# Self-attention's output projection from fp16 halves, as three fp16 products, in place of fp32 matmuls

## The chip, the cores and the metric

The kernel runs on one core of one Trainium2 chip. Its time is in device microseconds (us), from runs of the whole kernel. The profile is of one more execution, with its own time.

## The reference

A decoder block on x of 16 x 256 tokens x 256 features: self-attention, cross-attention and a quantised feed-forward part, each on a layer norm of x and added to it. The change is in self-attention, whose end is:

```python
a1 = _attn(q, k1, v1, causal=True)
a2 = _attn(q, ks, vs, causal=False)
a3 = _attn(q, kw, vw, causal=True)
g = gate[:, :, None, None, None]
out = g[:, 0] * a1 + g[:, 1] * a2 + g[:, 2] * a3
out = out.transpose(0, 2, 1, 3).reshape(B, T, N_HEAD * V_HEAD)
return out @ w_proj          # [256, 512] @ [512, 256] for each of the 16 rows
```

There are 16 heads with 32 value features each. The keys k1 come from a latent, ks from the 64 tokens with the highest importance, kw from x itself.

## The kernel before

Everything is written out in Python: self-attention is a program of periods c = -1 to 16, one for each of the 16 rows r of the batch (a "row" below), and each period has 16 slots, one for each head h. In slot h TensorE makes one task of a later part (queries, keys, rotated parts, for the same or the next row), the scores of head h, then the smaller steps that PE_STEPS lists for the slot, and in odd slots the values of two heads that lie four and five slots back. Every engine walks through the same slots in the same order, and waits on semaphores (the Signal objects; wait_ge counts per row). Small steps share three PSUM banks in turn: before a step TensorE waits until the last user of its bank has been read (bank_read).

The path of a head: scores (L641), row maxima on VectorE (maxima, L1061 to L1066), exps on ScalarE (L809), the fp16 upper half of the probabilities on ScalarE (L711), the lower half on GpSimd (L876), one transposing DMA for both (L418, on SP's queue), and the products with V (L672 to L675). Each pair of heads is then divided by its sums and added up on VectorE (head_pair, L1075 to L1083, into O). SP's queue also brings queries and keys from st to QK, 12 DMAs for each group of four heads (L430).

The output projection: for each group g of four heads, heads_transposes (L594) turns O into a bank, ScalarE copies it to OT (take, L778, written by the helper at L711), and projection (L603) multiplies OT by w_proj in fp32: 2 tiles of tokens x 4 groups = 8 matmuls with 256 moving columns. VectorE adds the bank to x_residual (L1024), and a DMA stores it. In the slots: heads0 in 9, heads1 in 13 of the row's own period; heads2 in 1, heads3 in 5 and proj in 6 of the next. Slots 2 to 8 also hold the next row's xnT, lat, srow, nT, krope, rank and gate, 9 its selT, 11 to 15 its values. The last row's projection comes when no other work is left.

Most other matmuls of this part are already made by product (L470): left and right are each two fp16 tiles, upper and lower, and three fp16 matmuls stand for one fp32 one. Their weights are loaded as fp32 into rooms, that is into tiles that are free in the beginning (Pr, PH, PT, st), and halved in the period c = -1: ScalarE writes the upper half with the factor WSCALE = 256 (upper_weights, L707), VectorE the lower (lower_weights, L915). HALVED_IN says in which slot. Activations are halved in the same way: a ScalarE copy of the bank to an fp16 tile, then on VectorE the bank less that copy (L993 for xnT, L1002 for nT, L1010 for selT).

Of the kernel before, what the change touches and what calls it, by code (L numbers as in the profile page):

```python
# [16 lines left out]
ALU = mybir.AluOpType  # L17
# [7 lines left out]
P = 128  # L25
ALL = slice(None)
B, T, C = 16, 256, 256
# [81 lines left out]
def self_attention(nc, io, x1_dram, ident, hmax):  # L109
# [4 lines left out]
    with ExitStack() as ctx:  # L114
        def sb(name, shape, dt=F32):
            return ctx.enter_context(nc.sbuf_tensor(name, shape, dt))

        def signal(name, per=1, first=0):
            return Signal(ctx.enter_context(nc.semaphore("s_" + name)), per, first)
# [13 lines left out]
        def both_rows(name, shape):  # L133
# [7 lines left out]
        w_kn = halved("w_kn", [P, GROUPS * P])  # L141
        w_v1 = halved("w_v1", [P, HEADS * VD])
        w_kr = halved("w_kr", [P, CT, 2 * P])
        w_proj = sb("w_proj", [P, GROUPS, C])
        g_lat = sb("g_lat", [P, 1])
        rope_k = sb("rope_k", [P, 2, T])
        rope_q = sb("rope_q", [P, 2, T])
# [48 lines left out]
        oinv = sb("oinv", [P, 4, 3])  # L196
        oscaled = sb("oscaled", [P, 4, 3, VD])
        O = sb("O", [P, 2, TT, GROUP, VD])
        OT = sb("OT", [P, GROUPS, T])

        ps = ctx.enter_context(nc.psum_tensor("ps", [P, 8, 512], F32))
        flat = ps[:, 0:4, :].rearrange("p a b -> p (a b)")

        early = [(ident, "ident"), (w_lat, "w_lat"), (w_imp, "w_imp"), (before, "before"), (g_lat, "g_lat")]
        loads = [(meanw, "meanw"), (uptri, "uptri"), (iota64, "iota64"), (rope_k, "rope_k"), (rope_q, "rope_q"),
                 (maskb, "maskb"), (identb, "identb"), (w_proj, "w_proj")]

        rooms = {"Pr": Pr[:, :, :].rearrange("p a b -> p (a b)"),
                 "PH": PH[:, :, :, :].rearrange("p a b c -> p (a b c)").bitcast(F32),
# [5 lines left out]
        for tile, name, room in ((w_kr, "w_kr", "PT"), (w_win, "w_win", "PH"), (w_kn, "w_kn", "st1"),  # L215
                                 (w_q, "w_q", "st1"), (w_sel, "w_sel", "PT"), (w_v1, "w_v1", "Pr"),
                                 (w_winv, "w_winv", "Pr"), (w_selv, "w_selv", "PT")):
            flat_ = [t[:, :] if len(t.shape) == 2 else t[:, :, :].rearrange("p a b -> p (a b)") for t in tile]
            size, at = flat_[0].shape[1], taken.get(room, 0)
            to_halve.append((name, flat_, rooms[room][:, at:at + size]))  # L220
            taken[room] = at + size
        EARLY = 16 * len(early) + 2
        SETUP = 16 * (len(loads) + len(to_halve)) + 14
        WEIGHTS_NEEDED = {"krope": 1, (0, 0): 2, (0, 1): 3, (0, 2): 4, (0, 3): 5, "value2": 6, "value0": 7, "value4": 8}
        HALVED_IN = {6: (0, 2), 8: (2, 4), 9: (4, 5), 10: (5, 7), 11: (7, 8)}

        s_w = signal("setup", 0)
        s_early = signal("early_setup", 0)
# [45 lines left out]
        s_pv = signal("heads_ps", HEADS)  # L274
        s_oop = signal("head_pair_ops", 3 * HEADS // 2)
        s_oT_ps = signal("headsT_ps", GROUPS, first=1)
        s_oT = signal("headsT", GROUPS)
        s_proj = signal("proj_ps", 1, first=1)
        s_x1 = signal("x1", 1)
        s_out = signal("stored", 16)  # L280
# [37 lines left out]
        def bank_read(eng, r, step):  # L318

            if step == "xnT":  # L320
                s_low.wait_ge(eng, r, 1)
            elif step == "lat":
                s_ms.wait_ge(eng, r, 4)
            elif step == "srow":
                s_rankop.wait_ge(eng, r, 6)
            elif step == "gate":
                s_gexp.wait_ge(eng, r, 1)
            elif step == "nT":
                s_low.wait_ge(eng, r, 2)
            elif step == "krope":  # L330
                s_mul.wait_ge(eng, r, 1)
            elif step == "rank":
                s_rankop.wait_ge(eng, r, 10)
            elif step == "selT":
                s_low.wait_ge(eng, r, 3)
            elif step == "proj":
                s_x1.wait_ge(eng, r, 1)
            elif isinstance(step, str) and step.startswith("heads"):
                s_oT.wait_ge(eng, r, int(step[5:]) + 1)
            elif isinstance(step, str):  # L340
                s_v.wait_ge(eng, r, nth_value(step) + 1)
            else:
                g, n = step
                if n in (0, 2, 3):
                    s_mul.wait_ge(eng, r, nth_product(step) + 1)
                if n in (1, 3):
                    s_copy.wait_ge(eng, r, 3 * g + {1: 1, 3: 3}[n])
# [44 lines left out]
        @block.sync  # L392
        def _(sp):
            prime(sp, *s_group)
            def load(r, tile, sig):
                sp.dma_start(tile[:, :, :], io["x"][bass.ds(r, 1)].rearrange(
                    "o (i p) c -> p (o i) c", p=P)).then_inc(sig.sem, 16)

            load(0, xin, s_x)
            for tile, name in early:  # L400
                dst = tile[:, :] if len(tile.shape) == 2 else tile[:, :, :]
                sp.dma_start(dst, io[name]).then_inc(s_early.sem, 16)
            for name, _, room in to_halve:
                src = io[name]
                sp.dma_start(room, src if len(src.shape) == 2 else src.rearrange("p a b -> p (a b)"))\
                    .then_inc(s_w.sem, 16)
            for tile, name in loads:
                src = io[name]
                dims = len(tile.shape)
                dst = tile[:, :] if dims == 2 else tile[:, :, :] if dims == 3 else tile[:, :, :, :]  # L410
                sp.dma_start(dst, src).then_inc(s_w.sem, 16)

            def transpose(r, h):

                s_pl.wait_ge(sp, r, h + 1)
                s_pv.wait_ge(sp, r, h + 1 - RING)
                n = nth_head(r, h) % RING
                sp.dma_start_transpose(PT[:, n, :, :], halves_of(r, h).rearrange("p a b -> p (a b)"))\  # L418
                    .then_inc(s_pt[n // 2].sem, 16)

            def group(r, g):

                s_s.wait_ge(sp, r, GROUP * (g - 1), 1 if g < 2 else 0)
                s_rot.wait_ge(sp, r, 1 + 3 * (g + 1))
                s_copy.wait_ge(sp, r, 3 * (g + 1))
                for j in range(GROUP):
                    for part in range(PARTS):
                        sp.dma_start(QK[PART * part:PART * (part + 1), g % 2, j, :],  # L430
                                     st[PART * j:PART * (j + 1), g % 2, part, :])\
                            .then_inc(s_group[g % 2].sem, 16)

            def period(c, par, prev, cur, nxt):
                for h in range(HEADS):
                    if h == 0 and cur:
                        group(c, 1)
                    if h == 4 and cur:
                        group(c, 2)
                    if h == 8 and cur:  # L440
                        group(c, 3)
                    if h == 12 and nxt:
                        group(c + 1, 0)
                    if h == 0 and prev:
                        transpose(c - 1, HEADS - 1)
                    if h and cur:
                        transpose(c, h - 1)
                    if h == 8:
                        if prev:
                            s_x1.wait_ge(sp, c - 1, 1)  # L450
                            sp.dma_start(x1_dram[bass.ds(c - 1, 1)].rearrange("o p c -> p (o c)"),
                                         xres[:, :, :].rearrange("p a b -> p (a b)")).then_inc(s_out.sem, 16)
                        if c + 2 < B:

                            s_xn.wait_ge(sp, c + 1, 2)
                            load(c + 2, xin, s_x)
                    if h == 12 and cur:

                        s_out.wait_ge(sp, c, 0)
                        load(c, xres, s_xres)  # L460

            periods(sp, period)
            s_out.wait_all(sp, B)

        @block.tensor
        def _(pe):
# [130 lines left out]

            def projection(r):
                bank = step_bank(r, "proj")
                s_oT.wait_ge(pe, r, GROUPS)  # L600
                for i in range(TT):
                    for g in range(GROUPS):
                        m = pe.matmul(bank[:, i * C:(i + 1) * C], OT[:, g, i * P:(i + 1) * P], w_proj[:, g, :],  # L603
                                      start=(g == 0), stop=(g == GROUPS - 1))
                m.then_inc(s_proj.sem, 1)

            makes = {"xnT": normed_transposes, "lat": latents, "srow": importance, "gate": gate_logits,
# [91 lines left out]
        def _(act):  # L699
# [10 lines left out]
            def copy(out, src, sig, scale=1.0):  # L710
                act.activation(out, src, ACT.Copy, scale=scale).then_inc(sig.sem, 1)  # L711
# [36 lines left out]
            def take(r, par, step):  # L748
# [24 lines left out]
                elif isinstance(step, str) and step.startswith("heads"):  # L773
                    g = int(step[5:])
                    s_oT_ps.wait_ge(act, r, g + 1)
                    if g == 0:
                        s_proj.wait_ge(act, r, 0)
                    copy(OT[:, g, :], bank[:, 0:T], s_oT)  # L778
                elif isinstance(step, str) and step.startswith("value"):
                    k = int(step[5:])  # L780
                    s_v_ps.wait_ge(act, r, nth_value(step) + 1)
# [119 lines left out]
        def _(dve):  # L901
# [87 lines left out]
            def take(r, par, step):  # L989
# [31 lines left out]
                elif step == "proj":  # L1021
                    s_proj.wait_ge(dve, r, 1)
                    s_xres.wait_ge(dve, r, 16)
                    dve.tensor_tensor(xres[:, :, :].rearrange("p a b -> p (a b)"), bank,  # L1024
                                      xres[:, :, :].rearrange("p a b -> p (a b)"), ALU.add).then_inc(s_x1.sem, 1)
                elif isinstance(step, str) and step.startswith("value"):
                    k = int(step[5:])
                    s_vu.wait_ge(dve, r, nth_value(step) + 1)
# [1348 lines left out]
```

## Time and profile before

| | |
|---|---|
| median of 3 runs | 1944.7 us (1940.42 to 1945.72) |
| profiled execution | 1941.41 us, span 1939.6 us |
| granted TensorE clock, mean | 0.907 |
| TensorE busy (matmuls, weight loads) | 83%, 67% of the span |
| VectorE, ScalarE, GpSimd busy | 72%, 67%, 49% |
| projection L603 | 256 records between 162.7 and 1237.2 us |

Self-attention takes the first 1238 us or so, cross-attention and feed-forward the rest. "PE" is TensorE's matmuls and "PEld" its weight loads, "DVE" VectorE, "ACT" ScalarE, "POOL" GpSimd, "SPq" the DMA queue of SyncE. Matmul records overlap: their durations are longer than the distance from one start to the next. An fp32 matmul leaves two records. The releaser in brackets is the last thing that an idle engine waited for.

### The profile page before, as it was taken

How to read it: one execution, taken by the hardware profiler on the slowest of the kernel's cores; microseconds unless marked ns; L12 is line 12 of the kernel's file. 1: busy time of each engine (PE TensorE's matmuls, PEld its weight loads, DVE VectorE, ACT ScalarE, POOL GpSimd, SP SyncE). 2: the span in 40 equal slices, each digit the busy share in tenths (PEclk: the TensorE clock that was granted, in tenths of full speed). 3: DMA queues.
4: the chain of work that ended last, by engine and by line, in shares of the span. 5: the costliest groups of instructions: out<-in, count | busy, mean ns of one | idle time of the engine just before them, and what ended most of it. 6: DMA issues, size and time to landing. Idle time of an engine off the chain costs nothing. (4 is left out here: it accounts for less than half of the span.)

```text
span 1939.6 us, 50082 instructions
## 1 busy us (share of the span) xinstructions
PE 1603.9 (83%) x18478; PEld 1303.8 (67%) x18478; DVE 1397.0 (72%) x3320; ACT 1302.0 (67%) x3234; POOL 947.8 (49%) x711
## 2 busy tenths in 40 slices
PE   3899999999999999999999998468788739960039
PEld 2678778778778778778778776357667628850038
DVE  4777777777777777777777775367777745659876
ACT  3677877877877877877877876256666625569443
POOL 0466666666666666656666665245555410014530
PEclk7999999999999999999999998669888869985569
DMA  4598899988989988988998989445565533330434
GB/s 171 118 192 183 180 188 184 185 181 187 180 189 183 185 185 182 187 185 182 181 188 183 186 176 192 139 79 121 123 136 105 124 86 114 130 125 0 148 125 128
DMA packets 636633, 301.41 MB, mean 155 GB/s; under 512 B 579968, under 2 KB 593280, under 8 KB 636032
## 3 DMA queue, kind: packets, MB, share of 16 engines
q1 hardware_dynamic: 636416, 298.51, 69.7%
q8 instruction: 137, 2.24, 0.5%
q14 instruction: 80, 0.66, 0.1%
HBM read 46.49 MB, written 29.36 MB: 39 GB/s over the span
## 5 line engine op out<-in xcount | busy, mean ns | idle before, releaser
L876 POOL TENSOR_TENSOR PH<-Pr,PH 128x896 f16<-128x896 f32 x256 | 483.2, 1888 | 117.1 <-ACT PH L711 117.1
L809 ACT ACTIVATE Pr<-ps,nmax 128x256 f32<-128x256 f32 (+2 forms) x1536 | 451.8, 403 | 117.0 <-DVE nmax L1066 116.5
L641 PE MATMUL ps<-QK 96*128 96x128 f32 (+2 forms) x2048 | 500.5, 372 | 3.5 <-ACT Pr L809 2.3
L856 POOL TENSOR_TENSOR st<-rot 128x512 f32<-128x512 f32 (+1 forms) x208 | 211.6, 1018 | 371.0 <-DVE rot L986 371.0
L641 PEld LDWEIGHTS ps<-QK 96*128 96x128 f32 x2048 | 292.1, 193 | 84.1 <-issue 72.0
L711 ACT ACTIVATE PH<-Pr 128x896 f16<-128x896 f32 x256 | 243.3, 950 | 26.4 <-DMA PT<-PH 11.2
L1061 DVE TENSOR_REDUCE nmax<-ps 128x2 f32<-128x512 f32 x256 | 175.2, 684 | 66.8 <-PE ps L641 66.4
L641 PE MATMUL ps<-maskb,identb 128*128 128x128 bf16 x1024 | 184.8, 221 | 0.0
L672 PE MATMUL ps<-V_upper,PT 128*128 128x33 f16 x2048 | 168.7, 178 | 15.8 <-DMA PT<-PH 15.6
L672 PEld LDWEIGHTS ps<-V_upper,PT 128*128 128x128 f16 x2048 | 162.2, 97 | 24.1 <-issue 19.3
L2084 PE MATMUL ps<-wdT_upper,oq_upper 128*128 128x256 f16 x192 | 53.0, 276 | 143.2 <-DVE oq_lower L2278 143.2
L675 PE MATMUL ps<-V_upper,PT 128*128 128x33 f16 x2048 | 168.4, 178 | 0.0
L673 PE MATMUL ps<-V_lower,PT 128*128 128x32 f16 x2048 | 168.3, 177 | 0.0
L673 PEld LDWEIGHTS ps<-V_lower,PT 128*128 128x128 f16 x2048 | 158.2, 96 | 5.3
L675 PEld LDWEIGHTS ps<-V_upper,PT 128*128 128x128 f16 x2048 | 157.9, 96 | 0.0
L641 PEld LDWEIGHTS ps<-maskb,identb 128*128 128x128 bf16 x1024 | 101.2, 99 | 65.3 <-issue 48.8
L2117 ACT ACTIVATE q<-G,inv 128x768 int16 (+1 forms) x96 | 88.7, 933 | 82.0 <-DVE G L2254 29.0
L1030 DVE SCALAR_TENSOR_TENSOR V_lower<-ps,gate,V_upper 128x512 f16<-128x512 f32 (+1 forms) x96 | 71.8, 748 | 83.2 <-ACT V_upper L787 82.9
L1678 POOL TENSOR_TENSOR PH<-Pf,PH 128x1280 f16<-128x1280 f32 x32 | 83.6, 2613 | 91.9 <-ACT PH L1521 91.9
L2084 PEld LDWEIGHTS ps<-wdT_upper,oq_upper 128*128 128x128 f16 x192 | 19.1, 99 | 145.9 <-DVE oq_lower L2278 143.5
L474 PE MATMUL ps<-xnT_upper,w_win_lower 128*128 128x256 f16 x384 | 106.5, 277 | 0.0
L473 PE MATMUL ps<-xnT_lower,w_win_upper 128*128 128x256 f16 x384 | 106.4, 277 | 0.0
(299 smaller groups left out, 4759.1 us busy)
## 6 DMA issues: line engine op xcount, KB each, us to landing
QK<-st SPq DMA_DIRECT2D x768, 104.0 KB, 2.2
u_scratch<-ubuf SPq DMA_DIRECT2D x16, 768.0 KB, 3.5
ubuf<-u_scratch SPq DMA_DIRECT2D x16, 768.0 KB, 4.3
PT<-PH SPq DMA_TRANSPOSE x288, 4.1
xin<-in_x SPq DMA_DIRECT2D x16, 256.0 KB, 3.2
x_residual<-in_x SPq DMA_DIRECT2D x16, 256.0 KB, 3.4
x_scratch<-x_residual SPq DMA_DIRECT2D x16, 256.0 KB, 2.8
x<-x_scratch SPq DMA_DIRECT2D x16, 256.0 KB, 3.2
```

Source lines behind the costliest of these rows:

```text
L473: pe.matmul(out, left[0], right[1], start=False, stop=False)
L474: return pe.matmul(out, left[1], right[0], start=False, stop=stop)
L641: return pe.matmul(out, left, right, start=start, stop=stop, skip_group_check=True)
L672: pe.matmul(to, up, VU[par][:, tile, h, :], start=first, stop=False, skip_group_check=True)
L673: pe.matmul(to[:, 0:VD], up, VL[par][:, tile, h, :], start=False, stop=False, skip_group_check=True)
L675: m = pe.matmul(to, low, VU[par][:, tile, h, :], start=False, stop=n == len(pieces) - 1, skip_group_check=True)
L711: act.activation(out, src, ACT.Copy, scale=scale).then_inc(sig.sem, 1)
L809: m = act.activation(Pr[:, h % 2, to:to + width], S[:, 64 + at:64 + at + width], ACT.Exp, bias=nmax[:, h % 2, c:c + 1])
L856: pool.tensor_tensor(out, rot1[:, k % 2, :, 0:width], rot2[:, k % 2, :, 0:width], ALU.add)\
L876: pool.tensor_tensor(both[:, 1, :], Pr[:, h % 2, :], both[:, 0, :], ALU.subtract)\
L1061: dve.tensor_reduce(m[:, 0:2], both(S1, T, T + KEEP), AX.X, ALU.max, negate=True)\
L2117: act.activation(out, src, ACT.Copy, scale=inv[:, stage:stage + 1]).then_inc(sig.sem, 1)
```

## The change

OT and w_proj become pairs of fp16 tiles, with the same space in all. W_proj is no longer among the plain loads: it comes in two pieces of 2 x 256 columns, into free places of PH and PT, and both are halved in slot 12 of the period c = -1. ScalarE's copy of the transposed heads writes OT's upper half; a new step of VectorE, one for each group, writes the lower half, and signals s_oTl, for which the projection and the next user of the bank wait. The projection calls product. VectorE's addition divides by WSCALE on the way.

```diff
-        w_proj = sb("w_proj", [P, GROUPS, C])
+        w_proj = halved("w_proj", [P, GROUPS, C])
-        OT = sb("OT", [P, GROUPS, T])
+        OT = halved("OT", [P, GROUPS, T])
-                 (maskb, "maskb"), (identb, "identb"), (w_proj, "w_proj")]
+                 (maskb, "maskb"), (identb, "identb")]
+        for n, room in ((0, "PH"), (1, "PT")):
+            flat_ = [t[:, 2 * n:2 * n + 2, :].rearrange("p a b -> p (a b)") for t in w_proj]
+            to_halve.append(("w_proj_%d" % n, flat_, rooms[room][:, taken[room]:taken[room] + 2 * C]))
-        HALVED_IN = {6: (0, 2), 8: (2, 4), 9: (4, 5), 10: (5, 7), 11: (7, 8)}
+        HALVED_IN = {6: (0, 2), 8: (2, 4), 9: (4, 5), 10: (5, 7), 11: (7, 8), 12: (8, 10)}
-        s_oT = signal("headsT", GROUPS)
+        s_oT = signal("headsT_upper", GROUPS)
+        s_oTl = signal("headsT_lower", GROUPS)
...
-                s_oT.wait_ge(eng, r, int(step[5:]) + 1)
+                s_oTl.wait_ge(eng, r, int(step[5:]) + 1)
...
             def projection(r):
                 bank = step_bank(r, "proj")
-                s_oT.wait_ge(pe, r, GROUPS)
+                s_oTl.wait_ge(pe, r, GROUPS)
                 for i in range(TT):
                     for g in range(GROUPS):
-                        m = pe.matmul(bank[:, i * C:(i + 1) * C], OT[:, g, i * P:(i + 1) * P], w_proj[:, g, :],
-                                      start=(g == 0), stop=(g == GROUPS - 1))
+                        m = product(bank[:, i * C:(i + 1) * C], cut(OT, ALL, g, slice(i * P, (i + 1) * P)),
+                                    cut(w_proj, ALL, g, ALL), start=(g == 0), stop=(g == GROUPS - 1))
...
-                    copy(OT[:, g, :], bank[:, 0:T], s_oT)
+                    copy(OT[0][:, g, :], bank[:, 0:T], s_oT)
...
-                    dve.tensor_tensor(xres[:, :, :].rearrange("p a b -> p (a b)"), bank,
-                                      xres[:, :, :].rearrange("p a b -> p (a b)"), ALU.add).then_inc(s_x1.sem, 1)
+                    dve.scalar_tensor_tensor(xres[:, :, :].rearrange("p a b -> p (a b)"), bank, 1.0 / WSCALE,
+                                             xres[:, :, :].rearrange("p a b -> p (a b)"), ALU.mult, ALU.add)\
+                        .then_inc(s_x1.sem, 1)
+                elif isinstance(step, str) and step.startswith("heads"):
+                    g = int(step[5:])
+                    s_oT.wait_ge(dve, r, g + 1)
+                    dve.tensor_tensor(OT[1][:, g, :], bank[:, 0:T], OT[0][:, g, :], ALU.subtract)\
+                        .then_inc(s_oTl.sem, 1)
```

VectorE's new step is in the branch of its slot loop that comes after the maxima of the slot.

## Rows read from the trace of the kernel before

**Rows 1.** Windows: busy us (records) of PE, PEld, DVE, ACT, POOL, granted clock, DMA share, GB/s.

```profile
800.00:900.00 100.00, 98.35 (x1204) 80.11 (x1203) 77.96 (x219) 78.78 (x218) 62.94 (x44) 1.00 0.89 182
```

**Rows 2.** Waits of TensorE, 200 to 1200 us: total us, times, longest.

```profile
PE ps L481 <- ACT xn L711: 17.2, 13, 1.4
PE ps L672 <- DMA PT<-PH: 3.8, 6, 2.0
```

**Rows 3.** Timeline of TensorE around two projections: start us, us, what, idle before.

```profile
816.40 3.67 PE L603 MATMUL ps<-w_proj,OT 128*128 128x256 f32 x16
819.90 0.38 PE L511 MATMUL ps<-ident,nlat 128*128 128x128 f32 x2
...
1180.18 3.67 PE L603 MATMUL ps<-w_proj,OT 128*128 128x256 f32 x16
```

**Rows 4.** Timelines of ScalarE, VectorE and TensorE, slots 9 to 2.

```profile
834.80 0.39 ACT L711 ACTIVATE OT<-ps 128x256 f32<-128x256 f32 x1
...
835.49 0.49 DVE L1010 SCALAR_TENSOR_TENSOR selT_lower<-ps,selT_upper 128x128 f16<-128x128 f32 x2 [1.61 <-ACT selT_upper L711]
...
839.76 1.76 ACT L809 ACTIVATE Pr<-ps,nmax 128x256 f32<-128x256 f32 x6 [1.67 <-DVE nmax L1066]
...
852.33 0.75 DVE L1030 SCALAR_TENSOR_TENSOR V_lower<-ps,gate,V_upper 128x512 f16<-128x512 f32 x1 [1.43 <-ACT V_upper L787]
...
872.34 0.63 PE L481 MATMUL ps<-ident,xn 128*128 128x128 f32 x4 [1.41 <-ACT xn L711]
...
875.84 0.69 DVE L993 SCALAR_TENSOR_TENSOR xnT_lower<-ps,xnT_upper 128x512 f16<-128x512 f32 x1 [1.84 <-ACT xnT_upper L711]
```

**Rows 5.** Timeline of ScalarE in slots 5 and 6, and VectorE's first maximum of slot 7.

```profile
814.34 0.39 ACT L711 ACTIVATE OT<-ps 128x256 f32<-128x256 f32 x1
...
820.32 0.48 ACT L711 ACTIVATE nT_upper<-ps,g_lat 128x256 f16<-128x256 f32 x1 [2.96 <-PE ps L511]
...
823.12 0.69 DVE L1061 TENSOR_REDUCE nmax<-ps 128x2 f32<-128x512 f32 x1 [0.48 <-PE ps L641]
```

**Rows 6.** TensorE: nine fp16 products of slot 4 and the step behind; its weight loads by line.

```profile
805.83 0.27 PE L472 MATMUL ps<-xnT_upper,w_win_upper 128*128 128x256 f16 x1
...
806.81 0.92 PE L641 MATMUL ps<-QK 96*128 96x448 f32 x2
...
L474 PEld LDWEIGHTS ps<-xnT_upper,w_win_lower 128*128 128x128 f16 x34 | 3.3, 97 | 0.4
```

**Rows 7.** Groups by line, VectorE, 800 to 900 us: busy, mean ns, idle before.

```profile
L1002 DVE SCALAR_TENSOR_TENSOR nT_lower<-ps,g_lat,nT_upper 128x256 f16<-128x256 f32 x2 | 1.0, 484 | 0.1
```

**Rows 8.** Timeline of VectorE in slots 5 and 6.

```profile
814.10 0.22 DVE L1075 RECIPROCAL oinv<-ps 128x12 f32<-128x12 f32 x1
...
817.65 0.28 DVE L1066 TENSOR_REDUCE nmax<-ps 128x2 f32<-128x128 f32 x1
820.11 0.69 DVE L1024 TENSOR_TENSOR x_residual<-ps,x_residual 128x512 f32<-128x512 f32 x1 [2.18 <-PE ps L603]
```

**Rows 9.** SP's queue, TensorE's values in slot 7, and the page's time to landing.

```profile
818.16 8.98 SPq L418 DMA_TRANSPOSE PT<-PH  x4
...
824.82 0.18 PE L672 MATMUL ps<-V_upper,PT 128*128 128x33 f16 x1
...
PT<-PH SPq DMA_TRANSPOSE x288, 4.1
```

**Rows 10.** The last row's projection: timelines, and windows as in rows 1.

```profile
1231.24 6.33 PE L603 MATMUL ps<-w_proj,OT 128*128 128x256 f32 x16 [0.57 <-ACT OT L711]
...
1232.00:1234.00 2.00, 2.00 (x7) 1.55 (x6) 0.00 (x0) 0.00 (x0) 0.00 (x0) 0.50 0.00 0
```

**Rows 11.** The start: timelines of ScalarE and VectorE.

```profile
25.08 0.63 ACT L707 ACTIVATE w_kr_upper<-PT 128x512 f16<-128x512 f32 x1 [4.53 <-DMA w_proj<-in_w_proj]
...
59.73 0.74 DVE L1030 SCALAR_TENSOR_TENSOR V_lower<-ps,gate,V_upper 128x512 f16<-128x512 f32 x1
62.10 0.75 DVE L1030 SCALAR_TENSOR_TENSOR V_lower<-ps,gate,V_upper 128x512 f16<-128x512 f32 x1 [1.63 <-ACT V_upper L787]
```

More of the change, by code:

```diff
@@ L221, in self_attention @@
             taken[room] = at + size
+        for n, room in ((0, "PH"), (1, "PT")):
+            flat_ = [t[:, 2 * n:2 * n + 2, :].rearrange("p a b -> p (a b)") for t in w_proj]
+            to_halve.append(("w_proj_%d" % n, flat_, rooms[room][:, taken[room]:taken[room] + 2 * C]))
         EARLY = 16 * len(early) + 2
         SETUP = 16 * (len(loads) + len(to_halve)) + 14
-        WEIGHTS_NEEDED = {"krope": 1, (0, 0): 2, (0, 1): 3, (0, 2): 4, (0, 3): 5, "value2": 6, "value0": 7, "value4": 8}
-        HALVED_IN = {6: (0, 2), 8: (2, 4), 9: (4, 5), 10: (5, 7), 11: (7, 8)}
+        WEIGHTS_NEEDED = {"krope": 1, (0, 0): 2, (0, 1): 3, (0, 2): 4, (0, 3): 5, "value2": 6, "value0": 7, "value4": 8, "proj": 10}
+        HALVED_IN = {6: (0, 2), 8: (2, 4), 9: (4, 5), 10: (5, 7), 11: (7, 8), 12: (8, 10)}
         s_w = signal("setup", 0)
@@ L403, in _ @@
             for name, _, room in to_halve:
-                src = io[name]
+                src = io["w_proj"][:, 2 * int(name[-1]):2 * int(name[-1]) + 2, :] if name[:-2] == "w_proj" else io[name]
                 sp.dma_start(room, src if len(src.shape) == 2 else src.rearrange("p a b -> p (a b)"))\
```

## Prediction, made before the changed kernel was built or run

> **What bounds the kernel now.** The windows view first: in a stretch of 100 us in the middle of self-attention TensorE is busy 98.35 us, at a granted clock of 1.00, with VectorE and ScalarE at 78 and 79 us and the DMA engines at 0.89 [rows 1]. Such a busy share can be made of overlapping records, so I read the waits of TensorE next. In 1000 us it waited 17.2 us for ScalarE's xn, once in each of 13 rows, and 3.8 us for the transposing DMAs [rows 2]. So a row of the batch (72.76 us, from the tenth to the fifteenth projection, 816.40 to 1180.18, five rows [rows 3]) belongs to TensorE except for some 1.3 us. That wait tells that there is a second chain nearly as long, and its place decides what a shorter matmul is worth. I followed it back in the timelines of one row. TensorE waits 1.41 us at 872.34 for xn; from slot 8 to slot 1 ScalarE and VectorE release each other in turn, for example ScalarE's exps for VectorE's maxima at 839.76, and VectorE's selT_lower at 835.49 for ScalarE's copy [rows 4]. The start of that alternation is VectorE at 823.12, which waits 0.48 us for TensorE's scores of slot 7 [rows 5]. From slot 2 to slot 7 TensorE sets the time, from slot 7 to slot 2 of the next row ScalarE and VectorE do. The projection is in slot 6, in TensorE's own part.
>
> **The change part by part.**
>
> *The products.* The projection starts at 816.40 and the next step (L511) at 819.90 [rows 3]: 3.50 us for 16 fp32 records (each of the 8 matmuls has two), 0.219 us each. The duration column (0.38) overlaps; starts are what counts. An fp16 product over 256 columns with a full weight load ahead of each is in the trace in the same form: L472 at 805.83, and nine such records until 806.81, so 0.109 us each [rows 6]. Three products for each of 8 matmuls are 24 x 0.109 = 2.62 us. Saved: 3.50 - 2.62 = 0.88 us a row, on TensorE, in its own part. Fifteen projections (rows 0 to 14) lie beside the next row's work.
>
> An fp16 weight load takes 97 ns [rows 6]. If loads came due, 24 x (0.097 + 0.109) = 4.94 us would be 1.44 us more than 3.50. The nine records of rows 6 run at 0.109 with a load before each, so I take them as hidden; 4.94 stays as a rival. The Trainium skill has a rule on the side of that rival: in TensorE: Matmul & The Clock Gate, section The mechanism, a weight load overlaps a running matmul only when the two use different row groups, and here all use the full array. By it the change would be a loss; the trace disagrees, with 0.109 us from start to start.
>
> *The subtraction.* VectorE gets one operation for each of four groups: 128x256, fp32 PSUM and fp16 in, fp16 out. Nearest is L1002, the same shape, at 0.48 us [rows 7]. The ends of such records overlap the next operation's start, so I estimate 0.40 of the engine's time. ScalarE's copy to OT stays and writes fp16. The new wait (s_oT on VectorE) stands behind maxima of the slot; queued behind it are the head pair, the products and the maxima of the next slot. By slot:
> - heads3, slot 5: the maxima end near 814.10, where the head pair (L1075) starts; OT is copied at 814.34 + 0.39 = 814.73 [rows 5, 8]. VectorE stands still some 0.6 and works 0.4: late by 1.0 us. Maxima of slot 6 end at 817.93, then 818.9; ScalarE takes them after its nT copy, which waits for TensorE until 820.32 and ends at 820.80, and with the change 0.88 earlier, at 819.9 [rows 5, 8]. That leaves 1.0 us: free. TensorE comes to the projection at 816.40, the lower half is there at 815.2: free.
> - heads2, slot 1: the same pattern, as late or a little less (I estimate 0.85), but at its end VectorE waits 1.84 us for xnT_upper [rows 4]: free.
> - heads1, slot 13: VectorE waits 1.43 us for ScalarE's V_upper, which comes after OT in its queue [rows 4]: free.
> - heads0, slot 9: VectorE waits there for selT_upper (835.47), and OT is finished at 834.80 + 0.39 = 835.19 [rows 4]. The subtraction fills 835.2 to 835.6: 0.1 us late, and this lies on the alternation. 0.1 us a row. Bounds: 0, and 0.4, if it starts only with selT_upper.
>
> So a row wins 0.88 - 0.10 = 0.78 us, 15 rows 11.7. The bank that heads hold is freed 0.5 us later; its next user is the third step after it (nT at 819.90 for heads3 [rows 3]): free.
>
> *DMA and queues.* QK and PT keep their transfers. The queue issues four transposes from 818.16, the first (head 3) lands about 4.1 later, near 822.3; values of heads 2 and 3 start at 824.82 [rows 9], then at 823.9. Cover 1.6 us of 2.5. SP loses no time otherwise.
>
> *The last row.* Its projection stands alone: 1231.24 for 6.33 us, at a granted clock of 0.50 for most of it (1.2 GHz) [rows 10]. Fp16 at that clock: twice 0.109 x 24 = 5.2, against 6.33, so 1.1 less; the subtraction now stands in the chain, 0.4 and a hand-over of 0.05 to 0.1. Net -0.6 us.
>
> *The addition to x_residual* becomes scalar_tensor_tensor over the same 512 columns. L993 is one with the same operands at 0.69 [rows 4]; the present one has 0.69 [rows 8]: zero.
>
> *The start.* W_proj comes in two pieces, 512 KB as before, one issue more (0.5 us) among 17; ScalarE waits 4.53 us for the last load before its first conversion [rows 11]. Bandwidth, not issue, seems to end that wait: zero, bounds -0.5 and +0.5. In slot 12 ahead of row 0 ScalarE converts 2 x 128x512 (0.63 each [rows 11]) while TensorE makes the next values, for which it has to wait anyway. VectorE, done at about 60.4 with V_lower of value0, makes two lower halves: 2 x 0.69 (the time of an operation over 512 columns, L993 [rows 4]) end at 61.8, before the 62.10 until which it waits 1.63 us for V_upper [rows 11]. Beside a GpSimd operation one may stretch; I take 0.2 and keep 0 to 1.5 us.
>
> **Sum.** -11.7 - 0.6 + 0.2 = -12.1 us. Against the profiled execution (1941.4 us, span 1939.6) 1929.3; against the median of the runs, 1944.7, which is 3.3 above the profiled one, 1932.6. I say 1932. All bounds together: saving 15 x 0.48 = 7.2 less 1.5 + 0.5, so about 5, to 13.2 + 0.6 + 0.5, so about 14.
>
> **The rivals.**
> - *The ScalarE/VectorE chain runs through the whole row.* Then TensorE's 0.88 becomes a longer wait at xn, and the 0.1 of heads0 remains: 15 x 0.1 - 0.6 + 0.2 = +1, 1945. For it: the wait of 1.3 us exists in all 13 rows [rows 2]. Against it: from 816.4 to 820.3 ScalarE idles 2.96 us for TensorE's nT, VectorE 2.18 for the projection [rows 5, 8]; both shift with TensorE. Chance 0.10.
> - *The new wait on VectorE lands on the path.* Slots 5 and 1 make VectorE 1.0 and 0.85 late, with 1.0 us of cover in slot 5 and at most the 1.84 in slot 1. Once the cover is used up (the wait or the subtraction 0.9 longer, or the same late step going through GpSimd's rotation to the transposes), up to 1.95 a row is on the path: 15 x (1.95 - 0.88) = +16, 1961. Slower begins where more than 0.88 a row is lost. Chance 0.05.
> - *Weight loads come due:* (1.44 + 0.1) x 15 = +23, 1968. Chance 0.02.
> - *Transposes come late:* the saving shrinks where values wait for a DMA (6 waits in 1000 us now [rows 2]). Each row may give back up to 0.88; half of it makes 1938. Chance 0.08, with part of the saving left.
>
> **How the numbers follow.** Forecast 0.75, 1932, its own range 1927 to 1940 (the bounds above against both 1941.4 and 1944.7). With the late transposes that holds 0.83. The range for 8 in 10 is 1926 to 1942: a little more at both ends for bounds that may be drawn too tight; above it lie the two slow rivals, 0.07, and most of the first, 0.10. About 0.3% (6 us) is what a measurement of this kernel can tell from no change. Faster by more: the forecast and half of the late transposes, less its upper edge, 0.80. Within: 0.13. Slower: 0.07.
>
> **What would show it.** L472 to L474 with w_proj: 24 records in about 2.6 us; from the projection's first record in one row to the next 71.9 us in place of 72.76; xn's wait still 1.3 to 1.5 us (2.2 would be the first rival). VectorE: a new wait of about 0.5 us for OT in slots 1 and 5, none of TensorE's for OT_lower but in the last row. Wrong would be: more idle of TensorE before L641, L672 or w_proj's products, or products further apart than 0.11 us.

## The result, and the profile after

| | before | after |
|---|---|---|
| median, six runs each, taken together | 1945.2 us | 1935.1 us (1932.6 to 1936.7) |
| ratio, 95% interval | | 0.995 (0.9936 to 0.9964), so 7.0 to 12.4 us less |
| profiled execution, its span | 1941.4, 1939.6 us | 1932.6, 1930.8 us |
| granted TensorE clock, mean | 0.907 | 0.906 |

The forecast was 1932 us (1926 to 1942), faster by more than 0.3% with a chance of 0.8. The measured median is 3 us above it and 0.5% below the kernel before.

The projection after, TensorE's timeline (start, us, what): its first and its last record, and the next step, where [rows 3] had 816.40 and 819.90.

```profile
812.31 0.27 PE L476 MATMUL ps<-w_proj_upper,OT_upper 128*128 128x256 f16 x1
812.42 0.27 PE L477 MATMUL ps<-w_proj_lower,OT_upper 128*128 128x256 f16 x1
...
814.82 0.27 PE L478 MATMUL ps<-w_proj_upper,OT_lower 128*128 128x256 f16 x1
814.93 0.38 PE L515 MATMUL ps<-ident,nlat 128*128 128x128 f32 x2
```

24 records, 0.109 us apart, 2.62 us from 812.31 to 814.93, against 3.50. That is the forecast size to the hundredth.

VectorE's timeline of slots 5 to 7, then of slot 9 (in brackets the idle time ahead and its releaser), beside [rows 8] and [rows 4].

```profile
810.68 0.42 DVE L1034 TENSOR_TENSOR OT_lower<-ps,OT_upper 128x256 f16<-128x256 f32 x1 [0.58 <-ACT OT_upper L715]
811.02 0.22 DVE L1085 RECIPROCAL oinv<-ps 128x12 f32<-128x12 f32 x1
...
814.58 0.28 DVE L1076 TENSOR_REDUCE nmax<-ps 128x2 f32<-128x128 f32 x1
815.13 0.69 DVE L1028 SCALAR_TENSOR_TENSOR x_residual<-ps,x_residual 128x512 f32<-128x512 f32 x1 [0.27 <-PE ps L478]
...
818.15 0.69 DVE L1071 TENSOR_REDUCE nmax<-ps 128x2 f32<-128x512 f32 x1 [0.49 <-PE ps L645]
...
830.25 0.42 DVE L1034 TENSOR_TENSOR OT_lower<-ps,OT_upper 128x256 f16<-128x256 f32 x1 [1.34 <-ACT OT_upper L715]
830.59 0.48 DVE L1014 SCALAR_TENSOR_TENSOR selT_lower<-ps,selT_upper 128x128 f16<-128x128 f32 x2
```

The subtraction stands in slot 5 with a wait of 0.58 us and takes 0.34 of the engine (810.68 to 811.02). VectorE's wait for the projection, 2.18 us before, is down to 0.27: nearly all of the cover in slots 5 and 6 is used, but not quite. The wait for slot 7's scores is the 0.48 of [rows 5] again, and the addition to x_residual takes 0.69 as before.

ScalarE in slot 6, and TensorE's waits between 200 and 1190 us (total us, times, longest), beside [rows 5] and [rows 2].

```profile
815.35 0.47 ACT L715 ACTIVATE nT_upper<-ps,g_lat 128x256 f16<-128x256 f32 x1 [2.06 <-PE ps L515]
```

```profile
PE ps L485 <- ACT xn L715: 18.1, 13, 1.4
PE ps L676 <- DMA PT<-PH: 3.8, 5, 2.2
PE ps L645 <- ACT Pr L813: 2.2, 6, 0.6
```

ScalarE's idle time ahead of nT_upper was 2.96 and is 2.06: as much shorter as the projection, so ScalarE moved up with TensorE. Xn's wait stays at 1.4, and the transposes are waited for no more than before.

*The row.* It is read from one addition to x_residual to the next. VectorE, before and then after:

```profile
239.69 0.69 DVE L1024 TENSOR_TENSOR x_residual<-ps,x_residual 128x512 f32<-128x512 f32 x1 [2.17 <-PE ps L603]
312.01 0.69 DVE L1024 TENSOR_TENSOR x_residual<-ps,x_residual 128x512 f32<-128x512 f32 x1 [2.17 <-PE ps L603]
```

```profile
815.13 0.69 DVE L1028 SCALAR_TENSOR_TENSOR x_residual<-ps,x_residual 128x512 f32<-128x512 f32 x1 [0.27 <-PE ps L478]
886.66 0.69 DVE L1028 SCALAR_TENSOR_TENSOR x_residual<-ps,x_residual 128x512 f32<-128x512 f32 x1 [0.28 <-PE ps L478]
```

72.32 and 71.53 us. Five of the 14 rows of the kernel before lie within 0.02 of the first, five of after within 0.02 of the second; the others are up to 1.3 us longer. That repeating, shortest length is called the undisturbed row below (in every kernel the third shortest; in some kernels one row, or two, is shorter still). It fell by 0.80 us, the mean of the 14 rows by 0.85 (72.67 to 71.82).

### The profile page after: what moved, and what is told of

The parts are those of the page before. It is cut to its first block and busy times, and to the rows that moved or that the text cites. A ratio compares the mean times of both kernels' runs of the same rounds, so it can differ in the third digit from the quotient of the medians.

```text
span 1930.8 us, 50407 instructions
## 1 busy us (share of the span) xinstructions
PE 1588.5 (82%) x18606; PEld 1291.9 (67%) x18606; DVE 1422.0 (74%) x3386; ACT 1304.5 (68%) x3236; POOL 946.3 (49%) x711
```

## The experiments

All but the first are edits of the changed kernel. In the table "behind" is the span less the start of the last addition to x_residual, that is, stages whose code is the same everywhere. The ratios have their interval in brackets; the kernel before had medians of 1946.2 to 1946.4 beside them.

| kernel | median us | ratio | undisturbed row | last x_residual | behind |
|---|---|---|---|---|---|
| before | 1945.2 | | 72.33 | 1237.61 | 702.0 |
| before_again | 1949.7, one run | | 72.37 | 1242.57 | 705.3 |
| after | 1935.1 | 0.995 (0.9936 to 0.9964) | 71.52 | 1223.88 | 706.9 |
| after_again | 1936.2, one run | | 71.52 | 1231.67 | 702.7 |
| one_product | 1928.3 | 0.9909 (0.9889 to 0.9929) | 70.53 | 1218.92 | 709.7 |
| no_subtraction | 1930.9 | 0.9927 (0.9907 to 0.9946) | 71.43 | 1225.38 | 701.8 |
| six_products | 1971.9 | 1.0127 (1.0108 to 1.0145) | 74.10 | 1264.67 | 705.7 |
| slot9_twice | 1937.1 | 0.9947 (0.9931 to 0.9964) | 71.81 | 1232.02 | 705.3 |
| slots1_5_twice | 1932.4 | 0.9943 (0.9921 to 0.9964) | 71.53 | 1226.47 | 701.4 |
| nope_last | 1937.4 | 0.9946 (0.9933 to 0.996) | 72.02 | 1234.02 | 708.9 |
| xn_second | 1936.1 | 0.9963 (0.9946 to 0.9979) | 71.53 | 1228.92 | 705.1 |
| xn_first | 1940.0 | 0.9977 (0.9961 to 0.9993) | 71.78 | 1234.08 | 702.3 |
| slot13_only | 1936.4 | 0.996 (0.994 to 0.998) | 71.48 | 1227.61 | 705.3 |
| xn_second_slot13 | 1935.3 | 0.9953 (0.994 to 0.9967) | 71.47 | 1227.37 | 705.0 |

The undisturbed row repeats to 0.04 us between the two profiles of before and to 0.01 between those of after, while the whole times of one kernel spread by 4 to 13 us. The experiments are therefore judged by the row first. It tells what a row costs when nothing else disturbs it; the whole time goes by the mean of the rows, which is 0.2 to 0.7 us longer.

### What the two profiles alone can't tell: spread

> The kernel before once more, for a second profile. It asks how much of two differences between the profiles of before and after is only the spread from one execution to the next: row 0 (69.94 us before and 71.14 after, from its start to the next row's) and the stages behind self-attention, which gave back 4.9 of the 13.75 us though none of their code differs. If this is spread, the second profile of before differs from the first by about as much in these places: row 0 by 1 us, the stages behind self-attention by 3 to 5 us. If it belongs to the change, both profiles of before agree to within some tenths in each.

> The changed kernel once more, for a second profile. Spread: row 0 and the stages behind self-attention differ from the first profile of after by 1 us and by 3 to 5 us. Part of the change: the same 71.1 us for row 0, the same 4 to 5 us given back behind self-attention, and again loads that end 0.4 us later and 0.2 us of a stretched operation at the start.

Behind self-attention the same code took 702.0 and 705.3 us before, 706.9 and 702.7 after, and 701.4 to 709.7 over all 14 profiles. What looked like 4.9 us given back is this spread. The first addition to x_residual was at 166.45 and 169.48 before, at 167.38 and 168.82 after: spread as well. The time from ScalarE's first conversion to TensorE's transposes of xn is 51.12 and 51.13 before and 51.31 and 51.30 after, 0.18 more. In five more profiles with the same code up to there it is 50.96 to 51.31, so the 0.18 can't be told from spread. One thing that is new there is seen in VectorE's timeline, here with the one operation of GpSimd that lies beside (after):

```profile
60.82 1.38 DVE L919 SCALAR_TENSOR_TENSOR w_proj_lower<-PH,w_proj_upper 128x512 f16<-128x512 f32 x1
62.12 0.68 DVE L919 SCALAR_TENSOR_TENSOR w_proj_lower<-PT,w_proj_upper 128x512 f16<-128x512 f32 x1
62.72 0.74 DVE L1040 SCALAR_TENSOR_TENSOR V_lower<-ps,gate,V_upper 128x512 f16<-128x512 f32 x1
```

```profile
60.38 1.26 POOL L860 TENSOR_TENSOR st<-rot 128x512 f32<-128x512 f32 x1 [4.24 <-DVE rot L990]
```

Of two equal operations the first takes 1.38 us. V_lower, which waited 1.63 us for ScalarE in [rows 11], has no wait left and starts 0.20 later, counted from ScalarE's first conversion (62.72 - 25.50 against 62.10 - 25.08). That the stretch causes the whole 0.20 is not shown: in no_subtraction the operation takes 1.38 us as well, and V_lower starts at 62.59 - 25.72 = 36.87, 0.15 earlier than the 37.02 of before.

### Whose time is the projection's?

```diff
# one_product
-                        m = product(bank[:, i * C:(i + 1) * C], cut(OT, ALL, g, slice(i * P, (i + 1) * P)),
-                                    cut(w_proj, ALL, g, ALL), start=(g == 0), stop=(g == GROUPS - 1))
+                        m = pe.matmul(bank[:, i * C:(i + 1) * C], OT[0][:, g, i * P:(i + 1) * P],
+                                      w_proj[0][:, g, :], start=(g == 0), stop=(g == GROUPS - 1))
# six_products
+                        for k in range(2):
-                        m = product(..., start=(g == 0), stop=(g == GROUPS - 1))
+                            m = product(..., start=(g == 0 and k == 0), stop=(g == GROUPS - 1 and k == 1))
```

> From the changed kernel: the projection makes each of its 24 products twice, so its output is doubled. If the records cost 0.109 us each and stand in TensorE's own part, a row gets 24 x 0.109 = 2.62 us longer (71.5 to 74.1), the last row 3 to 5 us at the clock of that place: 15 x 2.62 + 4 = 43, about 1979 us, and the wait for xn stays at 1.4 us. If another chain ran through slot 6, it would hide part of it: with ScalarE and VectorE as the bound of the whole row, the row would grow by 2.62 less the 1.4 that TensorE waits for xn, 1.2 us, about 1957 us, and the wait for xn would be gone.

> From the changed kernel: the projection makes only the product of the two upper halves, 8 records in place of 24; the two products with a lower half are left out, so the projection's output has fp16's precision only. The projection gets 16 x 0.109 = 1.74 us shorter. If that part of the row belonged to TensorE alone, all of it would be won: 15 x 1.74 + 2 to 3 in the last row, about 1906 us. If ScalarE and VectorE set the time through the whole row, nothing but the last row's part: about 1932 us. My theory is TensorE's own part with a small room behind it: after the change VectorE waits 0.28 us for the projection and 0.49 us for the scores of slot 7, otherwise it works without a pause in slots 5 to 7, so after about 0.77 us more a row VectorE takes over: 15 x 0.77 + 2.5 = 14, about 1921 us, and the wait for xn grows by about 1 us a row.

TensorE's waits in six_products, then in one_product:

```profile
PE ps L485 <- ACT xn L717: 17.9, 13, 1.4
PE ps L678 <- DMA PT<-PH: 2.2, 5, 0.7
```

```profile
PE ps L485 <- ACT xn L715: 18.1, 13, 1.4
PE ps L476 <- ACT st L715: 9.6, 13, 0.9
PE ps L676 <- DMA PT<-PH: 8.2, 7, 2.8
```

24 records more make the row 2.58 us longer (71.52 to 74.10), all but 0.04 of their 2.62, and xn's wait stays at 1.4. Nothing runs beside slot 6 that could hide work of TensorE: the rival with one chain of ScalarE and VectorE through the whole row is refuted. (1971.9 is less than the 1979 expected. The last row's chain, described below, is 8.10 us, 1.9 to 3.0 more than in the changed kernel, where 4 was expected; and the mean of the 14 rows grew by 2.29 to 2.51 only (74.33 against 71.82 and 72.05), with TensorE waiting 2.2 us for transposes where it waited 3.8 and 5.2. The longer row hides part of what disturbs the shorter one.)

In the other direction there is an end. 16 records fewer are 1.74 us, and the row gets 0.99 shorter. Xn's wait, in which I had looked for the rest, did not grow. TensorE waits in another place instead: ahead of slot 10's first products, for ScalarE's copies to st of slot 9, which free their bank, 9.6 us in 13 rows, 0.74 a row. It also waits longer for transposes. So the changed kernel can win 1.0 us a row more in slot 6 and then meets ScalarE, not VectorE as I had it (0.77). Of 15 x 0.99 us the median shows 7 (1935.1 to 1928.3). A part is lost between the undisturbed row and the others: the mean of the 14 rows is 71.22, 0.60 and 0.83 less than in the two profiles of the changed kernel.

### Which subtraction costs something?

```diff
# no_subtraction
-                    s_oT.wait_ge(dve, r, g + 1)
-                    dve.tensor_tensor(OT[1][:, g, :], bank[:, 0:T], OT[0][:, g, :], ALU.subtract)\
-                        .then_inc(s_oTl.sem, 1)
-                s_oTl.wait_ge(pe, r, GROUPS)
+                s_oT.wait_ge(pe, r, GROUPS)
-                        m = product(bank[:, i * C:(i + 1) * C], cut(OT, ALL, g, slice(i * P, (i + 1) * P)),
+                        m = product(bank[:, i * C:(i + 1) * C], cut((OT[0], OT[0]), ALL, g, slice(i * P, (i + 1) * P)),
# slot9_twice; slots1_5_twice has (2, 3) in place of (0,)
+                    if g in (0,):
+                        dve.tensor_tensor(bank[:, T:2 * T], bank[:, 0:T], OT[0][:, g, :], ALU.subtract)
```

> From the changed kernel: VectorE's subtraction and its wait are left out; the projection and the bank's next user wait for ScalarE's copy instead, and the products read the upper half of the heads where the lower one stood, so the lower half's share is not computed. My theory: only heads0 in slot 9 cost something, 0.1 us a row, and the last row's hand-over 0.5 to 1.0: 1.5 + 0.8, so 2 to 3 us less than the changed kernel, about 1932.5 us; the row 71.4 in place of 71.5. If the subtractions of slots 5 and 1 lay on the path (VectorE 1.0 and 0.85 us late there), up to 1.9 us a row comes back: about 1907 us. If none of the four is on the path, the rows stay at 71.5 and 1934 us follows from the last row alone.

> From the changed kernel: in slot 9 alone (heads0) VectorE makes the subtraction twice, the first time into the unused columns of the bank. My theory has the alternation of ScalarE and VectorE on the path there, with only 0.1 of 0.4 us showing, since VectorE waits for selT_upper. The second operation has no such cover: the operation's own 0.33 to 0.42 us a row comes on top, 5 to 6 us in all, about 1941 us, the undisturbed row 71.9 in place of 71.5. If slot 9 isn't on the path, the row stays at 71.5 and the time at 1935 us.

> From the changed kernel: in slots 1 and 5 (heads2 and heads3) VectorE makes the subtraction twice, the first time into the unused columns of the bank. My theory: both are covered, slot 1 by VectorE's wait for xnT_upper behind it, slot 5 by the waits of 0.28 us for the projection and 0.49 us for the scores of slot 7. The undisturbed row stays at 71.5 us; only the last row shows one operation more, 0.4 us: 1935.5 us. If they are on the path: 2 x 0.33 to 2 x 0.42 a row, 10 to 12 us, about 1946 us.

Without the subtractions the row is 0.09 us shorter (71.52 to 71.43); I had 0.10. A second one in slot 9 costs 0.29 (71.81), a second one in each of slots 1 and 5 costs nothing (71.53). That is the forecast slot by slot: slot 9 lies on the alternation, slots 1 and 5 are covered. Slot 13 was not doubled; there VectorE's wait for V_upper, 1.43 us in [rows 4], is still 0.16 after the change, and all four together are 0.09. The doubled pair in slot 9:

```profile
832.97 0.43 DVE L1035 TENSOR_TENSOR ps<-ps,OT_upper 128x256 f32<-128x256 f32 x1 [1.34 <-ACT OT_upper L715]
833.31 0.41 DVE L1036 TENSOR_TENSOR OT_lower<-ps,OT_upper 128x256 f16<-128x256 f32 x1
833.64 0.48 DVE L1014 SCALAR_TENSOR_TENSOR selT_lower<-ps,selT_upper 128x128 f16<-128x128 f32 x2
```

From start to start an operation takes 0.34 us, so the row took over 0.29 of it. How it gets there can be read from two undisturbed rows, one of after (from 815.13) and one of slot9_twice (from 458.28):

```profile
834.84 1.77 ACT L813 ACTIVATE Pr<-ps,nmax 128x256 f32<-128x256 f32 x6 [1.71 <-DVE nmax L1076]
866.18 0.90 ACT L715 ACTIVATE xn<-xn,rstd 128x256 f32<-128x256 f32 x2
```

```profile
478.32 1.76 ACT L813 ACTIVATE Pr<-ps,nmax 128x256 f32<-128x256 f32 x6 [2.05 <-DVE nmax L1078]
509.62 0.91 ACT L715 ACTIVATE xn<-xn,rstd 128x256 f32<-128x256 f32 x2
```

Counted from the start of the row, ScalarE's next exps begin 0.33 later (20.04 against 19.71) and xn 0.29 later (51.34 against 51.05). TensorE's scores in between are not later (slot 10's begin at 23.37 against 23.53). So the delay travels from slot 9 to xn through ScalarE and VectorE, and reaches TensorE at its wait for xn: that is the path that the prediction had drawn. No_subtraction, laid beside after in the same way, is 0.05 to 0.06 earlier right behind slot 9 and 0.08 at xn. How much of slot 1's cover is used is told by VectorE's groups by line (busy, mean ns, idle before; 200 to 1190 us), after and then no_subtraction:

```profile
L997 DVE SCALAR_TENSOR_TENSOR xnT_lower<-ps,xnT_upper 128x512 f16<-128x512 f32 x13 | 9.0, 691 | 13.3 <-ACT xnT_upper L715 13.3
```

```profile
L996 DVE SCALAR_TENSOR_TENSOR xnT_lower<-ps,xnT_upper 128x512 f16<-128x512 f32 x13 | 9.0, 692 | 24.1 <-ACT xnT_upper L714 24.1
```

24.1/13 = 1.85 us of wait without the subtractions, 13.3/13 = 1.02 with them: VectorE is 0.83 late there, where the prediction estimated 0.85 of 1.84. In slots1_5_twice the wait is 0.69, so the second subtraction came out of it.

### The last row's projection

It stands alone, so its chain can be read off one execution. From ScalarE's start on the last OT to the addition to x_residual: 6.90 us in both profiles of before, 5.11 in after, 6.25 in after_again, 5.56 in no_subtraction. TensorE and its windows (as in [rows 1]) in the middle of it, after:

```profile
1222.06 0.42 PE L478 MATMUL ps<-w_proj_upper,OT_lower 128*128 128x256 f16 x1
1222.27 0.36 PE L476 MATMUL ps<-w_proj_upper,OT_upper 128*128 128x256 f16 x1
1222.47 0.27 PE L477 MATMUL ps<-w_proj_lower,OT_upper 128*128 128x256 f16 x1
1222.58 0.27 PE L478 MATMUL ps<-w_proj_upper,OT_lower 128*128 128x256 f16 x1
```

```profile
1221.00:1222.00 1.00, 1.00 (x6) 0.73 (x5) 0.00 (x0) 0.00 (x0) 0.00 (x0) 0.50 0.00 0
1222.00:1223.00 1.00, 1.00 (x9) 0.78 (x7) 0.00 (x0) 0.00 (x0) 0.00 (x0) 0.77 0.00 0
1223.00:1224.00 1.00, 0.84 (x8) 0.50 (x6) 0.12 (x1) 0.00 (x0) 0.00 (x0) 1.00 0.00 0
```

In after the granted clock rose from 0.50 to 1.00 in the middle of the projection, and the records went from 0.21 to 0.11 us apart. In after_again it stayed at 0.50 to the last record: 6.90 - 6.25 = 0.65 us won, where -0.6 was forecast. But before did not run at one clock either. Its clock rose at about 1236.6, 1.0 us ahead of the addition, and before_again's 1.0 us ahead of its own. The windows of before:

```profile
1236.00:1237.00 1.00, 1.00 (x5) 0.79 (x4) 0.00 (x0) 0.00 (x0) 0.00 (x0) 0.71 0.00 0
1237.00:1238.00 1.00, 0.57 (x3) 0.17 (x1) 0.39 (x1) 0.00 (x0) 0.00 (x0) 1.00 0.00 0
```

The 6.33 us of the prediction hold both clocks, and it set them against fp16 records at 0.50 alone. As an estimate, its 16 records at twice 0.219 would have taken 7.0 us, and the change would have won some 1.3 at one clock. That 0.65 came out is in part luck. The hand-over to VectorE and its subtraction lengthen the way from ScalarE's start to TensorE's first record from 0.53 us in no_subtraction to 0.98 in after_again, by 0.45 (0.45 to 0.5 predicted); the other 0.24 between 5.56 and 6.25 is the projection itself, whose last records ran at the higher clock in no_subtraction.

### Is there room left in the row?

TensorE's one long wait is for xn. Four kernels try to shorten it by ScalarE's order alone; all compute the same as the changed kernel.

```diff
-                    for r, step in slot_steps(c, h, prev, cur, nxt):
+                    steps = list(slot_steps(c, h, prev, cur, nxt))
+                    if h in (9, 13):                 # nope_last; slot13_only: (13,)
+                        steps.sort(key=lambda rs: rs[1] == TASK[h])
+                    for r, step in steps:
                         take(r, r % 2, step)
# xn_second: (1,) in place of (9, 13), and norm(c + 1, 1 - par) moved from behind the steps
# of slot 1 to between its two steps; xn_first: to ahead of them; xn_second_slot13: (1, 13)
```

> From the changed kernel: in slots 9 and 13 ScalarE takes the heads and selT (slot 9) or the heads and value1 (slot 13) ahead of its two copies to st, with nothing else altered; all results are the same. In the profile after, VectorE waits 1.34 us in slot 9 and 0.76 us in slot 13 for OT_upper, which stands behind 0.26 + 0.27 us of these copies. If ScalarE and VectorE alternate on the path there, both get 0.53 us earlier twice a row, so up to 1.0 us a row: the undisturbed row 70.5 in place of 71.5, the wait for xn 0.4 in place of 1.4, 15 us in all, about 1920 us. If TensorE's scores start the alternation anew in each of these slots (VectorE also waits 1.38 us for scores ahead of slot 9 and 1.05 us ahead of slot 13), nothing is won: 1935 us. If the queries and keys that these copies make now come late for their DMAs, TensorE waits for QK and the kernel gets slower, by up to 0.5 us a row: 1942 us.

> From the changed kernel: in slot 1 ScalarE takes the heads first, then the four operations of xn (the normalised x of the next row), then its two copies to st; all results are the same. In the profile after, TensorE's one long wait in a row is for xn (1.24 to 1.41 us), and xn stands behind 0.27 + 0.26 us of copies to st, whose bank TensorE needs only behind xnT. If TensorE sets the time from slot 2 to slot 7, as the prediction said, its start 0.53 us earlier is won whole: the undisturbed row 71.0 in place of 71.5, xn's wait 0.9 in place of 1.4, 8 us in all, about 1927 us. If ScalarE, which works without a pause through slot 1, sets the time, the row stays 71.5 and TensorE waits as much in another place: 1935 us. If the copies now come late, as they did in slot 9 of nope_last, the row gets longer.

> From the changed kernel: in slot 1 ScalarE takes xn first of all, then the heads, then its two copies to st. Xn comes 0.8 us earlier; VectorE's wait for the heads gets about 1.1 us longer, against 1.02 us that it waits for xnT_upper behind. If both covers hold: the row 70.7, about 1923 us. If VectorE's delay shows, as the rival in my prediction had it for slot 1 (a cover used up), the row is no better than that of xn_second, 71.0 to 71.5, and VectorE's wait for xnT_upper is gone.

> From the changed kernel: of nope_last only the part in slot 13, where ScalarE takes the heads and value1 ahead of its copies to st. nope_last had a row of 72.02 with a wait of TensorE of 0.6 to 1.0 us for the copies in slot 9, and none in slot 13, and its wait for xn was 0.3 shorter. If slot 13 lies on the alternation of ScalarE and VectorE, the row is 71.2 and xn's wait 1.1: about 1930 us. If the shorter wait was only the echo of slot 9's longer one, the row stays at 71.5: 1935 us.

> From the changed kernel: the orders of xn_second and slot13_only together, all results the same. If each wins its share (0.5 and 0.3 us a row) and TensorE has room for both in its wait of 1.4 us: the row 70.7, about 1923 us. If the second of them is worth nothing: as xn_second, 1927 us.

TensorE's waits in nope_last, then in xn_second:

```profile
PE ps L485 <- ACT xn L715: 14.4, 13, 1.4
PE ps L476 <- ACT st L715: 9.4, 13, 1.0
```

```profile
PE ps L485 <- ACT st L715: 17.0, 13, 1.3
```

nope_last makes the row 0.50 longer: the copies to st free TensorE's bank, and moving them back by 0.53 us in slot 9 opens a wait of 0.72 a row ahead of slot 10's products, where one_product ended too, while xn's wait gets 0.3 shorter. In xn_second TensorE waits as long as before, but now for st: XnT is the third step behind slot 1's own task in the rotation of three banks, so it needs both the copies to st, which free that bank, and xn. Whichever ScalarE does last is the one that the profile names. I had written that the copies are needed only behind xnT, which was a mistake in reading the rotation; the row stayed at 71.53. In xn_first VectorE got the heads later (OT_lower at 869.79 after 1.70 us of wait) and started xnT_lower at 873.95 with no wait before it: slot 1's cover of 1.02 us was used up. The row grew by 0.26, but that is already there before xnT_lower. GpSimd, ScalarE and TensorE in xn_first, then ScalarE and TensorE in xn_second:

```profile
867.05 0.71 POOL L859 TENSOR_TENSOR rstd<-vareps,minus_half 128x2 f32<-128x2 f32 x1
867.79 0.91 ACT L723 ACTIVATE xn<-xin,meanvar 128x256 f32<-128x256 f32 x2
869.66 0.36 ACT L738 ACTIVATE st<-ps 128x256 f32<-128x256 f32 x1
870.35 0.66 PE L485 MATMUL ps<-ident,xn 128*128 128x128 f32 x4 [1.31 <-ACT st L715]
```

```profile
867.94 0.36 ACT L738 ACTIVATE st<-ps 128x256 f32<-128x256 f32 x1
868.63 0.66 PE L485 MATMUL ps<-ident,xn 128*128 128x128 f32 x4 [1.27 <-ACT st L715]
```

Xn, first in line now, starts only when GpSimd's inverse root rstd is there (867.05 + 0.71). From the start of the row (818.08 and 816.62) the copies to st come at 51.58 in place of 51.32, TensorE's transposes at 52.27 in place of 52.01 and xnT_lower at 55.87 in place of 55.60: the same 0.26 in all three. So the row grew by ScalarE's wait for rstd. Whether a used-up cover of VectorE would lengthen it by itself, as my second rival had it, no run here shows; the change stops short of it. slot13_only wins 0.04 of 0.3 and the pair 0.05, at or near what two profiles differ by. None beats the changed kernel: the best median of the four is 1935.3 against 1935.1.

## Why the prediction was right, point by point

- *The products.* 3.50 to 2.62 us, as predicted. Loads did not come due: each record has a full-array weight load of 0.10 ahead of it and stands 0.109 from the next. The rival of 1968 us is refuted, and with it, for loads like these, the rule of the Trainium skill that was weighed there, overlap only between different row groups (TensorE: Matmul & The Clock Gate, The mechanism). The same section also has TensorE pull a load ahead when it goes to the background weight buffer, and 0.109 us agrees with that, though no trace here shows where a load goes.
- *Whose part slot 6 is.* TensorE's own: six_products adds 2.58 of 2.62. The first rival (1945) is refuted.
- *The subtractions.* Predicted 0 in slots 1, 5 and 13 and 0.10 in slot 9. Measured 0.09 in all, 0.05 to 0.06 of it right behind slot 9, and nothing for doubling slots 1 and 5. The operation itself takes 0.34 of VectorE rather than 0.40. VectorE's wait for OT in slot 5 is 0.58 (0.6 predicted).
- *The row.* -0.78 predicted, -0.80 measured in the undisturbed row, -0.85 in the mean of one pair of profiles and -0.78 in that of the other (72.83 to 72.05).
- *The transposes.* No more waits than before (3.8 us, against 3.8, and 5.2 against 5.3 in the second pair). The fourth rival did not happen, but in one_product, with the row another 1.0 shorter, the wait is 8.2.
- *The start.* +0.2 predicted. The stretched operation that was named is there, but its cost is not shown: +0.18 in both profiles of the changed kernel, -0.16 to +0.19 over the seven with this code.
- *The last row.* -0.6 predicted, -0.65 in one pair of profiles and -1.79 in the other. The prediction compared 5.2 us at one clock with 6.33 that held two, so this term was right in part by luck, and that the clock may rise earlier within the new projection (another 1.1) was not in the working.
- *The sum.* By these terms 15 x 0.80 + 0.65 - 0.18 = 12.5 us; the prediction had 12.1. The medians differ by 10.1, and the interval of 7.0 to 12.4 just misses the 12.5 and holds the 12.1. Of the 3.1 us between 1932 and 1935.1, 0.6 are the rounding of 1932.6 and 0.5 the median of before, which came out at 1945.2 with more runs; 2.0 are left. In the profiles the loss is not in self-attention: the last addition to x_residual comes 12.3 us earlier (1227.8 against 1240.1, means of two), and the mean row shortened as much as the undisturbed one. The stages behind it took 1.1 us more (704.8 against 703.7), well within their spread of 8. So spread would cover the 2.0, and no run here shows that it is more; that stays open. The step that missed is this last one: every term was set at its full size against the median, with nothing left for what else moves the whole time.
- *The chances.* The words behind "faster" give 0.75 and half of 0.08, which is 0.79 less an edge and not 0.80; nothing hangs on it.
- *In the expectations* three readings failed: where TensorE would wait in one_product (for ScalarE's copies to st of slot 9, not for xn), that ScalarE's order in slots 9 and 13 was free, and that xnT's bank was.

## What to carry to other kernels

An fp32 matmul can be replaced by three fp16 products at a gain even where every product needs a full weight load, if records of that very form, loads ahead of them, already stand close enough in the trace: here 24 x 0.109 against 16 x 0.219 us. Before counting the gain, find in whose part of the loop the matmul lies, and where the operation that makes the lower half finds a wait that it can fill; doubling one such operation or product shows it in one run, and the repeating shortest row shows it to 0.05 us where the whole time shows it to 5. Laying two such rows side by side also shows on which engine the delay travels. Where a reorder costs something, look for the first place that is late before naming the cause. A wait names only the last releaser: ahead of reordering an engine, list everything that the waiting instruction needs, its bank too.

## What the runs showed of the hardware beyond that

- VectorE's lower half of the first piece of w_proj (two inputs in SBUF) took 1.38 us beside a GpSimd operation that had started 0.44 ahead of it, the equal second one 0.68 alone, and this to 0.01 us in all 12 profiles that have it. The Trainium skill (SBUF — State Buffer, SBUF: two separate sides) says that the two engines share one pair of ports, which whichever starts first holds for its whole instruction, VectorE for operations with two SBUF inputs, and these only against a GpSimd operation that reads SBUF. The trace agrees in the main: GpSimd's operation ends at 60.38 + 1.26 = 61.64, and VectorE's next one starts 0.48 later at 62.12, where it takes 0.60 from start to start by itself. The subtraction with an input in PSUM took 0.40 to 0.43 us everywhere, with its output in SBUF as fp16 or in PSUM as fp32.
- The granted clock rose from 0.50 to 1.00 at about 1222.5 us, in the middle of the last projection, in one profile of the changed kernel and only at its last record in the other, with the same instructions ahead. It moved that chain by 1.14 us, more than the change did.
- The stages of 700 us behind self-attention, whose code is the same in every kernel, spread by 8 us over 14 profiles (701.4 to 709.7). A difference of 5 us between two single profiles there means nothing.
